# Four-layer graph network on one core: unmasked group sums at equal distances, read four tiles later

**Profiler page.** One profiled execution on the slowest core, in us unless ns is written; L12 is line 12 of the kernel. 1 busy time (PEld: TensorE's weight loads), 2 busy tenths in 40 slices (PEclk: granted clock), 3 DMA queues, 4 the chain that ended last, 5 costly groups with the idle time before them and its releaser, 6 DMA issues.

```text
span 1104.8 us, 17458 instructions
## 1 busy us (share of the span) xinstructions
PE 1037.5 (94%) x7349; PEld 603.5 (55%) x7349; DVE 643.1 (58%) x1137; ACT 472.4 (43%) x645; POOL 32.5 (3%) x52
## 2 busy tenths in 40 slices
PE   3879989998789999999999999999999999999988
PEld 2528988898634764674444444444444444444435
DVE  5598999889961281271277217831585147712785
ACT  5559688889571171281243013411342124301433
POOL 4022110000000000000000000000000000000000
PEclk9999999999989999999999999999999999999999
DMA  8910011110151030035011100210011001200002
GB/s 152 134 42 27 18 44 70 40 40 20 60 117 36 30 61 17 1 55 175 1 20 32 27 1 1 39 39 1 1 38 40 1 1 20 44 15 1 1 1 77
DMA packets 80778, 42.38 MB, mean 38 GB/s; under 512 B 63926, under 2 KB 77627, under 8 KB 79675
## 3 DMA queue, kind: packets, MB, share of 16 engines
q1 hardware_dynamic: 77626, 37.06, 13.0%
q0 software_dynamic: 2304, 4.20, 3.8%
q10 hardware_dynamic: 768, 0.00, 0.0%
HBM read 34.88 MB, written 4.26 MB: 35 GB/s over the span
## 4 chain that ended last, share of the span: by engine, by line
PE 77%; DVE 9%; issue 1%; ACT 1%; DVEq 0%
PE ps L488 35%; PE ps L723 14%; PE ps L719 14%; PE ps L534 5%; PE ps L632 4%; DVE arena L1200 3%; PE ps L618 3%; DVE arena L1186 2%; DVE arena L1129 2%; PE ps L667 1%; PE ps L538 1%; DVE arena L1170 1%; DVE arena L1176 0%; ACT arena L1040 0%; PE ps L674 0%
## 5 line engine op out<-in xcount | busy, mean ns | idle before, releaser
L488 PE MATMUL ps<-arena 128*128 128x512 fp8e4 x1792 | 391.2, 381 | 10.9 <-DVE arena L434 10.9
L488 PEld LDWEIGHTS ps<-arena 128*128 128x128 f16 x1792 | 175.9, 98 | 224.2 <-ACT arena L455 11.4
L525 DVE SCALAR_TENSOR_TENSOR arena<-ps,arena 128x512 f16<-128x512 f32 x56 | 38.5, 691 | 264.4 <-ACT arena L519 264.3
L879 ACT ACTIVATE arena<-arena 128x2048 fp8e4<-128x2048 f32 x96 | 183.3, 1987 | 1.8 <-PE ps L632 1.8
L719 PE MATMUL ps<-arena 128*128 128x512 f16 x720 | 175.0, 379 | 0.0
L723 PE MATMUL ps<-arena 128*128 128x512 f16 x720 | 175.0, 379 | 0.0
L519 ACT ACTIVATE arena<-ps 128x512 f16<-128x512 f32 x56 | 33.2, 596 | 270.0 <-PE ps L488 270.0
L632 PE MATMUL ps<-arena 128*128 128x132 f16 x2048 | 129.8, 224 | 18.4 <-DVE arena L1129 11.6
L632 PEld LDWEIGHTS ps<-arena 128*128 128x128 fp8e4 x2048 | 122.2, 99 | 22.7 <-DVE arena L1200 8.9
L1367 DVE SCALAR_TENSOR_TENSOR ps<-degb,vcol,ps 128x512 f32<-128x512 f16 x120 | 88.9, 752 | 60.5 <-PE ps L723 60.3
L723 PEld LDWEIGHTS ps<-arena 128*128 128x128 f16 x720 | 70.4, 98 | 85.0
(11 more groups left out here) (138 smaller groups left out, 751.7 us busy)
## 6 DMA issues: line engine op xcount, KB each, us to landing
arena<-source_scores SPq DMA_DIRECT2D x8, 1024.0 KB, 4.4
arena<-in_adj_t POOLq DMA_DIRECT2D x16, 256.0 KB, 20.6
arena<-in_x SPq DMA_DIRECT2D x2, 1024.0 KB, 7.5
residual<-arena SPq DMA_DIRECT2D x1, 2048.0 KB, 7.7
arena<-residual SPq DMA_DIRECT2D x1, 2048.0 KB, 8.4
out<-arena SPq DMA_DIRECT2D x8, 256.0 KB, 2.1
arena<-arena SPq DMA_TRANSPOSE x112, 2.5
arena<-in_l_r_t SPq DMA_DIRECT2D x3, 256.0 KB, 2.5
```

Of the source, the lines that this page charges most:

```text
L488: mm = nc.tensor.matmul(PS[:, n, :], HN[:, t, s, k * P:(k + 1) * P], adj[:, t, c * CH:(c + 1) * CH], start=(t == 0 and s == 0), stop=(t == ...
L525: nc.vector.scalar_tensor_tensor(QT[:, 1, k, c * CH:(c + 1) * CH], PS[:, n, :], 1.0 / ST, QT[:, 0, k, c * CH:(c + 1) * CH], ALU.mult, ALU. ...
L879: a_.activation(MS[:, n % NM, :], SBC[h % 2], ACT.Relu, scale=BIG, bias=BIGS[:, h, t:t + 1], saturate=False).then_inc(y_act, 1)
```

**Old kernel.**

| | us |
|---|---|
| median of three runs | 1105.14 |
| the profiled execution, its own time | 1106.68 |
| its span | 1104.8 |
| TensorE busy, matmuls | 1037.5 (94%) |
| VectorE busy | 643.1 (58%) |
| ScalarE busy | 472.4 (43%) |
| L632, masked matmuls, 2048 | 129.8 |
| L618, unmasked groups, 1024 matmuls | 66.9 |
| L1200, AND of masks, 128 | 85.3 |
| L879, masks by ScalarE, 96 | 183.3 |
| L1186, masks by VectorE, 32 | 43.3 |

**Task.**

```python
h = (x @ W_w.T + W_b).reshape(Bn, H, D)              # x: normalised, relu; H = 8, D = 32
s_src = jnp.einsum('bhd,d->bh', h, a_src)
s_dst = jnp.einsum('bhd,d->bh', h, a_dst)
e = jax.nn.leaky_relu(s_src[:, None, :] + s_dst[None, :, :], negative_slope=0.2)
e = jnp.where(adj[:, :, None] == 0, jnp.float32(-1000000000.0), e)
attn = jax.nn.softmax(e, axis=1)
h_prime = jnp.einsum('ijh,jhd->ihd', attn, h).reshape(Bn, H * D)
return jax.nn.elu(h_prime)
...
h = jnp.maximum(_layernorm(x, axis=-1), 0.0)
x = x + _L0_gnn_ref(h, adj, L0_gnn_W_w, L0_gnn_W_b, L0_gnn_a)
```

**Change tried.** The three tables below give, for each head, after which tiles TensorE computes a group, and after which tile VectorE reads it. In head 0 groups stood after tiles 2, 4, ..., 14 and after the last tile; they now stand after 1, 3, ..., 15. In heads 1 to 6 they stood after tiles 2, 4, 6 and after the last one (15); they now stand after 3, 7, 11 and 15. VectorE read the early groups of a head after its own tiles 5, 7, 9, ... (three tiles after TensorE's), and now reads them three tiles later in head 0 (4, 6, ..., 14) and four later in the others (7, 11, 15). A read that falls beyond tile 15 stands after tile 3 of the next head, as before: two reads of head 0, one of each other head. The number of groups, matmuls and reads is the same.

```diff
@@ -259,6 +259,10 @@
         BASE_AT = [sum(len(b) for b in BASES[:h]) for h in range(H)]
 
+        GAP = [T // max(1, len(b)) for b in BASES]
+        SUM_AT = [[GAP[h] * (m + 1) - 1 for m in range(len(BASES[h]))] for h in range(H)]
+        READ_AT = [[t + (3 if h == 0 else 4) for t in SUM_AT[h]] for h in range(H)]
+
@@ -635,11 +639,9 @@
                     mm.then_inc(m_used, 1)
-                    if t >= 2 and t % 2 == 0 and (t - 2) // 2 < len(bases) - 1:
-                        n = (t - 2) // 2
+                    if t in SUM_AT[h]:
+                        n = SUM_AT[h].index(t)
                         base_tensor(BASE_AT[h] + n, *bases[n])
-                for n in range(max(0, len(bases) - 1), len(bases)):
-                    base_tensor(BASE_AT[h] + n, *bases[n])
@@ -1187,7 +1189,6 @@
             sync(tabs, 2)
-            EARLY = [min(6, max(0, len(b) - 1)) for b in BASES]
             for h in range(H):
@@ -1208,16 +1209,18 @@
                         if t == 3:
                             head_sums(h - 1, 1)
                             head_sums(h - 1, 2)
-                            for m in range(EARLY[h - 1], len(BASES[h - 1])):
-                                base_sums(BASE_AT[h - 1] + m, *BASES[h - 1][m])
+                            for m, t_read in enumerate(READ_AT[h - 1]):
+                                if t_read >= T:
+                                    base_sums(BASE_AT[h - 1] + m, *BASES[h - 1][m])
                         if t in ENDS:
                             ENDS[t](h - 1, 0, T, h)
@@
-                    if t >= 5 and t % 2 and (t - 5) // 2 < EARLY[h]:
-                        base_sums(BASE_AT[h] + (t - 5) // 2, *BASES[h][(t - 5) // 2])
+                    if t in READ_AT[h]:
+                        m = READ_AT[h].index(t)
+                        base_sums(BASE_AT[h] + m, *BASES[h][m])
```

**Predicted.** The prediction took TensorE to bound head 0, VectorE's chain to close the later heads, and ScalarE to limit the light ones. Gains of 1.8 us in four heads and 1.2 in two, 9.6 in all: 1105.1 - 9.6 = 1095.5 us, range 1091 to 1101.

**After the run.** The kernel now needs 1.0% less time.

| | before | after |
|---|---|---|
| median, us (4 runs each) | 1106.0 (1104.85 to 1107.6) | 1095.05 (1094.66 to 1096.35) |
| ratio to before, 95% interval | | 0.9897 (0.9882 to 0.9911) |
| profiled execution, span, us | 1104.8 | 1094.6 |
| VectorE busy, whole span, us | 643.1 | 643.0 |

A forecast was written before the change was run, and what follows sets the result against it.

The forecast's parts named there:

- VectorE's work closes a head, so the head shortens by nearly all of its waits: Heads 1 to 6: two waits, 1.96 us a head, vanish; 1.8 us returns in each of the first four.
- Six heads hold 11.8 us of the 18.6 us of waits, and head 0 the other 6.8: First layer: VectorE's waits for groups, 1.96 us in each of six heads, the remaining 6.8 us placed in head 0.
- At each read TensorE is about 1 us ahead: VectorE's group reads: one tile more of distance and spread groups put TensorE about 1 us ahead, so waits vanish.
- Heads 5 and 6 are stopped by ScalarE, at 1.2 us: Last two of the six heads: ScalarE binds after about 1.1 us in head 6; 1.2 us gain taken for each.
- Head 0 stays bound by TensorE, its waits bring nothing: Head 0: TensorE busy 30.79 of 31.00 us, so removing the 6.8 us of waits put there gains nothing.
- The waits come because the groups are crowded into the first seven tiles: Early groups of a head: computing all three within seven tiles makes TensorE slowest where VectorE reads three tiles behind.
- groups at the end of a head would leave TensorE behind: Head sums: VectorE waits there instead, six heads each grow 0.7 us, 1109.3 us; slower by over 0.3% given 0.04.

**Why the prediction was right.**

**The main cause.** The kernel became faster because VectorE, whose work sets the length of heads 1 to 4, no longer stands waiting for TensorE's unmasked groups. Between the end of head 0 and the end of head 7 these waits fell from 14.6 to 1.5 us in the traces, and heads 1 to 6 took 143.83 us in place of 157.80, while VectorE's work stayed the same (643.1 and 643.0 us busy over the whole span). The change took 1095.05 us, against 1106.0 before. Four runs, timed beside the kernel before at 1106.9 us, bear this out as a series:

| what the kernel changes | waits for groups, us | heads 1 to 6, us | median, us |
|---|---|---|---|
| the places in head 0 alone | 13.0 | 156.19 | 1107.29 |
| groups in their old places, read four tiles later | 10.6 | 154.09 | 1104.44 |
| groups at equal distances, read three tiles later | 6.0 | 149.53 | 1099.38 |
| groups in their old places, read five tiles later | 2.9 | 144.28 | 1093.5 |

In every one of the six traces the heads take 141 to 144 us beside these waits.

**"VectorE's work closes a head, so the head shortens by nearly all of its waits": right.** The waits of one head were put at 1.36 + 0.60 = 1.96 us, of which 1.8 were to come back in each of heads 1 to 4. In heads 1 to 3 VectorE had waited 1.63, 1.96 and 1.97 us, and they shortened by 1.86, 1.77 and 2.13 us; head 4, with 3.50 us of waits, by 3.77. The total predicted was 9.6 us; the medians differ by 10.95. The predicted time, 1095.5 us, also started from a median of 1105.1 us, 0.9 below the final one of before, so a part of its closeness is luck.

**"Six heads hold 11.8 us of the 18.6 us of waits, and head 0 the other 6.8": mis-sized.** The two waits of head 2 were taken for all six. In the trace of before the single waits of heads 1 to 6 add up to 14.5 us, and head 0 has 4.07 us in three. The difference lies in heads 4 and 5, which wait 3.50 and 3.51 us.

**"At each read TensorE is about 1 us ahead": nearly right for the four heavy heads.** By the trace of after the first two groups of heads 3 and 4 end 0.9 to 1.1 us before VectorE comes to read them, the third group only 0.5 us before. The one wait for a group in heads 1 to 4, 0.36 us, is at the first read of head 2, in whose first matmuls TensorE's clock had fallen and had cost it 1.5 us. In head 5 VectorE meets waits of 0.19 and 0.38 us, in head 6 of 0.19 and 0.37, harmless since ScalarE sets their length.

**"Heads 5 and 6 are stopped by ScalarE, at 1.2 us": right in kind, and 0.2 us short.** Head 6 went from 24.41 to 23.01 us, 1.40 shorter, and ScalarE was busy for all 23.00 us of its window. Nothing on VectorE or TensorE alone can shorten these two heads further while ScalarE keeps that work.

**"Head 0 stays bound by TensorE, its waits bring nothing": right as far as it was tested.** With the places in head 0 alone changed, VectorE's waits there grew from 4.07 to 5.35 us, and the ratio to before was 0.9995 (0.9984 to 1.0006). TensorE was busy 30.79 of 31.00 us there before the change. No run took these waits away. The trace of that run has head 0 longer by 0.40 us; in it the group placed after tile 1 waits 0.24 us for a copy of the neighbour counts on VectorE. A cost of this size is within the noise of the times.

**"The waits come because the groups are crowded into the first seven tiles": only half right.** At the same distance of the read, equal spacing does pay: three tiles later 0.9929 against 1, four tiles later 0.9897 against 0.9977. But it is not needed: crowded groups read five tiles later gave 0.9879. What counts is whether the group has ended when VectorE comes to it.

**What the prediction left out: TensorE's clock.** Heads 4 and 5 waited 1.5 us longer than head 3 in the trace of before, since both begin with a slow stretch, which is described below; in that of after they don't. This is chance in part, as the stretches come at other places in every run. The whole spans differ by 10.2 us and not by the 14 us of the heads, because head 0 of the trace of after ended 3.85 us later. A better clock is not the cause of the gain: the mean granted clock of the four runs of the change was 0.988 to 0.989, and of the 18 runs of the kernel before seven had 0.989 as well and took 1105.5 to 1107.7 us.

The fear that groups at the end of a head would leave TensorE behind, with 1109.3 us, did not come true: VectorE waits nowhere for the masked matmuls in heads 1 to 6. The last group stood after tile 15 before the change too, and TensorE computes it while VectorE comes up to the head sums.

The Trainium skill's Perfetto Trace Analysis (Optimization Strategy) advises to find the gaps on the engine that limits a regime and to ask which semaphore ends them. By that, it was VectorE's gaps ahead of the group reads, and the runs agree: with them went the 11 us. The same section of the Trainium skill says that a gap which repeats on an engine that should be saturated can mean too few buffers. Here gaps of 1.36 or 1.37 and 0.60 us repeated in heads 2, 3 and 6, with similar ones in the others, and they went with the same two PSUM banks and twelve mask buffers; a new order of the instructions was enough.

**What to carry to other kernels.**

When one engine has both the most work and short waits for another engine's side product, work out for each such read when the product ends and when the reader would come if it never waited; put the read behind the later of the two. The place of the producer and the place of the reader are two handles on the same distance. Here moving the reader alone was enough (five tiles later, 1093.5 us); moving the producer alone was not tried. A read can also come too late, as a group may begin only when the one two before it has been read, but TensorE waited for no such read in the change or with the reads five tiles later (0.0 us ahead of its groups in both traces). Count the waits only in the stretches where the waiting engine is the limit, and look at what the next busiest engine allows before the gain is summed up: here ScalarE at 23.0 us a head.

**What was not expected of the hardware.**

**TensorE's clock falls in short stretches, and the schedule decides what one costs.** The windows of the trace of before over the first 39 matmuls of heads 3, 4, 5 and 6 (us; busy time of TensorE, its weight loads, VectorE, ScalarE and GpSimd; granted clock, DMA share, GB/s):

```profile
172.68:174.93 2.25, 2.25 (x39) 2.25 (x40) 2.25 (x5) 2.25 (x2) 0.00 (x0) 1.00 0.00 0
198.25:202.14 3.89, 3.89 (x40) 3.89 (x41) 3.89 (x7) 3.89 (x3) 0.00 (x0) 0.56 0.00 0
225.46:229.34 3.88, 3.88 (x39) 3.88 (x40) 3.88 (x7) 3.88 (x3) 0.00 (x0) 0.56 0.00 0
251.50:253.76 2.26, 2.26 (x40) 2.26 (x40) 2.26 (x5) 2.26 (x2) 0.00 (x0) 1.00 0.00 0
```

The granted clock was 0.56 in two of them, mostly the lower of the two levels, 1.2 GHz, and 39 matmuls took 1.6 us longer than at 2.4 GHz. TensorE had just stood idle twice, 1.05 and 0.93 us, for VectorE to sum the head; but it stood so ahead of head 3 too, where nothing fell, and in the other traces the slow stretches come at other places. The Trainium skill's TensorE: Matmul & The Clock Gate (What's actually happening) has the clock at full or half rate only and the moment of its change not tied to the kernel's start; the traces agree, with whole-speed windows at 1.00 and slow ones between 0.50 and 0.66, the higher figures where a change falls inside.

At the start of a head in the old schedule such a stretch goes straight into the time, as VectorE waits for the next groups: heads 4 and 5 lasted 1.63 and 1.64 us longer than heads 3 and 6, their like. In head 5 of before its reads waited like this:

```profile
231.47 0.43 DVE L1135 TENSOR_REDUCE arena<-ps 128x132 f32<-128x264 f32 x1 [1.48 <-PE ps L618]
235.24 0.43 DVE L1135 TENSOR_REDUCE arena<-ps 128x132 f32<-128x264 f32 x1 [1.43 <-PE ps L618]
239.00 0.43 DVE L1135 TENSOR_REDUCE arena<-ps 128x132 f32<-128x264 f32 x1 [0.60 <-PE ps L618]
```

3.51 us where head 2 has 1.96. At the end of a head it can cost nothing: in the run with head 0 alone changed, such stretches (granted clock 0.50 and 0.54) end heads 1 and 2, which lasted 27.30 and 27.28 us all the same. In the trace of after head 2 begins with such a stretch:

```profile
147.39:152.06 4.67, 4.67 (x56) 4.67 (x57) 4.67 (x8) 4.67 (x4) 0.00 (x0) 0.66 0.00 0
...
172.91:176.08 3.17, 3.17 (x55) 3.17 (x56) 3.17 (x5) 3.17 (x4) 0.00 (x0) 1.00 0.00 0
```

It cost TensorE 1.5 us (4.67 against 3.17 for the same matmuls in head 3), and yet VectorE waited only 0.36 us: the distance between the engines took up the rest. Head 2 lasted 25.51 us, 0.08 more than head 1, in which VectorE had 0.40 us more work (25.47 and 25.07 us busy), so the 0.36 us does show in the time. How much of the 11 us comes from this was not measured by itself.

**VectorE is slower while GpSimd works beside it.** Heads 1 and 2 last 1.7 to 2.1 us longer than head 3 in both kernels. In head 2 of before the timelines have these, two multiplications of GpSimd from 160.19 to 163.13 us and two instructions of VectorE:

```profile
160.19 2.94 POOL L396 TENSOR_TENSOR arena<-arena 128x528 f32<-128x528 f32 x2 [24.34 <-DVE arena L1107]
...
160.63 1.56 DVE L1170 SCALAR_TENSOR_TENSOR arena<-arena 128x512 f32<-128x512 f32 x1
162.12 2.09 DVE L1186 TENSOR_SCALAR arena<-arena 128x2048 fp8e4<-128x2048 f32 x1
```

Without GpSimd the same two read like this in head 4 of after:

```profile
209.09 0.68 DVE L1172 SCALAR_TENSOR_TENSOR arena<-arena 128x512 f32<-128x512 f32 x1
209.69 1.28 DVE L1188 TENSOR_SCALAR arena<-arena 128x2048 fp8e4<-128x2048 f32 x1
```

So the overlap costs about 1.7 us in a head whose length VectorE sets. It is in both kernels. In head 2 of after it falls on an AND (1.28 us, elsewhere 0.68) and on the first of the two above (1.56). What moving GpSimd's work would bring was not tried.
